# First attention: side work cut into one-bank tiles at four places of a unit, projections moved ahead of a block's maxima, a ring of four banks for the first group

### What does this kernel compute?

```python
qkv = jnp.einsum('bsi,oi->bso', x, w_qkv)
q, k, v = (to_heads(t) for t in jnp.split(qkv, 3, axis=-1))    # 16 heads of 8
logits = jnp.einsum('bhsd,bhtd->bhst', q, k) / math.sqrt(8)
logits = jnp.where(tril, logits, neg_inf)
probs = jax.nn.softmax(logits, axis=-1)
out = jnp.einsum('bhst,bhtd->bhsd', probs, v)
x = x + jnp.einsum('bsi,oi->bso', merge(out), w_out)
```

### What was edited?

The list of pairs becomes a list of single tiles. A block's projection is followed by two empty items and then its split (VectorE's part, an item of its own now); the next block's projection and split stand ahead of the maxima of the block before it. The items of a group are dealt out over four places of a unit: after the first scores, after the second scores, and two after the product with V. In the first group the tiles go round four banks (slots 0 and 1) and projections use slot 2; in later groups tiles alternate in the two banks of slot 2, as before. The mask's matmul follows its tile's matmul at once, where before it came after both matmuls of a pair.

```diff
-        A_PAIRS = [("qk", 0), ("v",)]
+        A_ITEMS = []
         for b_ in range(NB):
+            A_ITEMS += [("qk", b_), ("rest",), ("rest",), ("split", b_)]
+            if b_ == 0:
+                A_ITEMS += [("v",), ("rest",)]
             if b_:
-                A_PAIRS.append(("qk", b_))
-            A_PAIRS += [("max", i, u, hp) for i in range(4 * b_, 4 * b_ + 4) for u in range(b_ + 1) for hp in range(2)]
+                A_ITEMS += [("max", i, u, hh) for i in range(4 * b_ - 4, 4 * b_) for u in range(b_) for hh in range(4)]
+        A_ITEMS += [("max", i, u, hh) for i in range(12, 16) for u in range(NB) for hh in range(4)]
...
+        def items_beside(n, place):
+            at, of = 4 * n + place, 4 * len(A_UNITS)
+            return range(-(-len(A_ITEMS) * at // of), -(-len(A_ITEMS) * (at + 1) // of))
...
+        def bank_of(g, tile):
+            if g == 0:
+                return slot[tile // 2 % 2][:, 512 * (tile % 2):512 * (tile % 2) + 512]
+            return slot[2][:, 512 * (tile % 2):512 * (tile % 2) + 512]
...
+        def pe_item(pe, g, j):
+            item, par = A_ITEMS[j], g % 2
+            if item[0] == "max":
+                _, i, u, hh = item
+                b, tile = i // 4, tiles_before(g, j)
+                passed = [x[1] for x in A_ITEMS[max(j - 6, 0):j] if x[0] == "split"]
+                if u == 0 and hh == 0 and i % 4 == 0:
+                    pe.wait_ge(s["a_split"], START + NB * g + b + 1)
+                    pe.wait_ge(s["a_apart"], START + NB * g + b + 1)
+                if g == 0:
+                    if tile >= 4:
+                        pe.wait_ge(s["a_max"], START + tile - 3)
+                elif passed:
+                    pe.wait_ge(s["a_split"], START + NB * g + passed[-1] + 1)
+                    pe.wait_ge(s["a_max"], START + tile - 1)
+                else:
+                    pe.wait_ge(s["a_max"], START + tile - 1)
...
+                mm = pe.matmul(o[:, 0:width], QH[par][hh][:, 128 * i:128 * i + 128],
+                               KT[par][:, 512 * u:512 * u + width], start=True, stop=True)
+                if u == b:
+                    mm = pe.matmul(o[:, width - 128:width], ident_b[:, :], mask_qk[:, :],
+                                   start=False, stop=True, skip_group_check=True)
+                mm.then_inc(s["a_s1"], 1)
+            if item[0] == "qk":
+                b = item[1]
...
+                if g:
+                    pe.wait_ge(s["a_max"], START + tiles_before(g, j))
+                if b == 1:
+                    pe.wait_ge(s["a_vsb"], START + g + 1)
+                elif g == 0 and b:
+                    pe.wait_ge(s["a_split"], START + b)
...
@@ units, TensorE
                     if half:
+                        if g + 1 < A_GROUPS:
+                            for j in items_beside(n, 1):
+                                pe_item(pe, g + 1, j)
                         values(at)
...
                     if g + 1 < A_GROUPS:
-                        for j in pairs_beside(n, half):
-                            pe_pair(pe, g + 1, j)
+                        for place in ((0,), (2, 3))[half]:
+                            for j in items_beside(n, place):
+                                pe_item(pe, g + 1, j)
@@ units, ScalarE
-                        for j in pairs_beside(n, half):
-                            act_pair(act, g + 1, j)
+                        for place in ((0,), (1, 2, 3))[half]:
+                            for j in items_beside(n, place):
+                                act_item(act, g + 1, j)
@@ VectorE
-            if kind == "qk":
-                b = A_PAIRS[j][1]
+            if kind == "split":
+                b = A_ITEMS[j][1]
```

More of the change, by code:

```diff
@@ L1175, in build @@
         A_ALL = [(g, n) for g in range(A_GROUPS) for n in range(len(A_UNITS))]
-        A_PAIRS = [("qk", 0), ("v",)]
+        A_ITEMS = []
         for b_ in range(NB):
+            A_ITEMS += [("qk", b_), ("rest",), ("rest",), ("split", b_)]
+            if b_ == 0:
+                A_ITEMS += [("v",), ("rest",)]
             if b_:
-                A_PAIRS.append(("qk", b_))
-            A_PAIRS += [("max", i, u, hp) for i in range(4 * b_, 4 * b_ + 4) for u in range(b_ + 1) for hp in range(2)]
-        A_TILES = 2 * sum(pair[0] == "max" for pair in A_PAIRS)
+                A_ITEMS += [("max", i, u, hh) for i in range(4 * b_ - 4, 4 * b_) for u in range(b_) for hh in range(4)]
+        A_ITEMS += [("max", i, u, hh) for i in range(12, 16) for u in range(NB) for hh in range(4)]
+        A_TILES = sum(item[0] == "max" for item in A_ITEMS)
         A_TURN = {11: 0, 17: 1, 29: 2}
[L1186 to L1191, removed]
-        def tiles_before(g, j):
-            return A_TILES * g + 2 * sum(pair[0] == "max" for pair in A_PAIRS[:j])
+        A_LAST = [max(j for j, item in enumerate(A_ITEMS) if item[0] == "max" and item[1] // 4 == b) for b in range(NB)]
+        A_TURN_ALONE = {A_LAST[b] + 12: b for b in range(3)}
+        def items_beside(n, place):
+            at, of = 4 * n + place, 4 * len(A_UNITS)
+            return range(-(-len(A_ITEMS) * at // of), -(-len(A_ITEMS) * (at + 1) // of))
+        def tiles_before(g, j):
+            return A_TILES * g + sum(item[0] == "max" for item in A_ITEMS[:j])
+        def bank_of(g, tile):
+            if g == 0:
+                return slot[tile // 2 % 2][:, 512 * (tile % 2):512 * (tile % 2) + 512]
+            return slot[2][:, 512 * (tile % 2):512 * (tile % 2) + 512]
         def turn_beside(g, n):
@@ L1291, in sp_first @@
                                      .rearrange("a i t -> a (i t)")).then_inc(s["a_dma"], 16)
[L1293 to L1303, removed]
-                width = min(512, 128 * (i + 1) - 512 * u)
[L1305 to L1323, removed]
-                if kind == "qk":
[L1325 to L1335, removed]
@@ new lines, in pe_item @@
+        def pe_item(pe, g, j):
[15 more added lines that the diff above has]
+                    pe.wait_ge(s["a_max"], START + tile - 1)
+                width = min(512, 128 * (i + 1) - 512 * u)
+                o = bank_of(g, tile)
+                mm = pe.matmul(o[:, 0:width], QH[par][hh][:, 128 * i:128 * i + 128],
[6 more added lines that the diff above has]
+                b = item[1]
+                cols = slice(512 * b, 512 * b + 512)
+                if g:
[4 more added lines that the diff above has]
+                    pe.wait_ge(s["a_split"], START + b)
+                for e, w in enumerate((wq_rows, wk_rows)):
+                    mm = pe.matmul(slot[2][:, 512 * e:512 * e + 512],
+                                   w[:, 4 * g:4 * g + 4, :].rearrange("p h r -> p (h r)"), normed[:, cols],
+                                   start=True, stop=True)
+                mm.then_inc(s["a_qk"], 1)
+            if item[0] == "v":
+                pe.wait_ge(s["a_split"], START + NB * g + 1)
+                for k in range(NCH):
+                    mm = pe.matmul(slot[2][:, 32 * k:32 * k + 32], normed[:, k * 128:k * 128 + 128],
+                                   wv_cols[:, 32 * g:32 * g + 32], start=True, stop=True)
+                mm.then_inc(s["a_v"], 1)
@@ L1346, in pe_first @@
             pe.wait_ge(s["ln_done"], START + NB)
-            for j in range(len(A_PAIRS)):
+            for j in range(len(A_ITEMS)):
                 if j in A_TURN_ALONE:
@@ L1351, in pe_first @@
                     pe_turn(pe, A_TURN_ALONE[j])
-                pe_pair(pe, 0, j)
+                pe_item(pe, 0, j)
             def scores(at, half):
@@ L1359, in scores @@
                     pe.wait_ge(s["a_exp"], START + 2 * at + half - 1)
+                else:
+                    pe.wait_ge(s["a_max"], START + A_TILES)
                 if k == 0 and half == 0:
@@ L1436, in pe_first, with act_item @@
             project(NB * A_GROUPS - 1)
-        def act_pair(act, g, j):
-            kind = A_PAIRS[j][0]
+        def act_item(act, g, j):
+            kind = A_ITEMS[j][0]
             if kind == "qk":
-                b = A_PAIRS[j][1]
+                b = A_ITEMS[j][1]
                 m = NB * g + b
@@ L1465, in act_first @@
             act_norm(act, LN_A)
-            for j in range(len(A_PAIRS)):
+            for j in range(len(A_ITEMS)):
                 if j in A_TURN_ALONE:
                     act_turn(act, A_TURN_ALONE[j])
-                act_pair(act, 0, j)
+                act_item(act, 0, j)
             def take_output(last):
@@ L1491, in act_first, with dve_item @@
                     if g + 1 < A_GROUPS:
-                        for j in pairs_beside(n, half):
-                            act_pair(act, g + 1, j)
+                        for place in ((0,), (1, 2, 3))[half]:
+                            for j in items_beside(n, place):
+                                act_item(act, g + 1, j)
             take_output(NB * A_GROUPS - 1)
[L1496 to L1499, removed]
+        def dve_item(dve, g, j):
+            kind, par = A_ITEMS[j][0], g % 2
```

(20 more changed lines are left out.)

### Where does the old version spend its time?

How to read it: one execution, slowest core, us unless ns; L and a number is a source line. 1 busy time by engine, 2 the same in 40 slices (tenths; PEclk the granted TensorE clock), 3 DMA queues, 4 the chain that set the end, 5 groups by cost and what they waited for, 6 DMA issues and landing times. The chain is left out here.

```text
span 6544.4 us, 186553 instructions
## 1 busy us (share of the span) xinstructions
PE 5755.6 (88%) x76063; PEld 3951.0 (60%) x76063; DVE 4565.4 (70%) x6115; ACT 3404.7 (52%) x4021; POOL 4279.6 (65%) x2122
## 2 busy tenths in 40 slices
PE   6888887888888888889999999999688888888887
PEld 3444446666667666656555555554476666666665
DVE  4445427888888888856556556552588888888886
ACT  1234355666666666623444444434466666666664
POOL 1000008878887888715777777778788878788884
PEclk6789898999999999989999999999899999999999
DMA  0000002222222222200000000000122222222221
GB/s 24 1 1 2 2 16 63 70 67 74 63 70 64 68 64 67 62 12 1 1 1 1 1 1 1 1 1 1 50 61 74 64 68 64 68 67 67 59 68 47
DMA packets 188334, 254.69 MB, mean 39 GB/s; under 512 B 60828, under 2 KB 81816, under 8 KB 187288
## 3 DMA queue, kind: packets, MB, share of 16 engines
q1 hardware_dynamic: 187416, 242.03, 14.2%
HBM read 38.98 MB, written 1.57 MB: 6 GB/s over the span
## 5 line engine op out<-in xcount | busy, mean ns | idle before, releaser
L2075 POOL TENSOR_TENSOR XB<-XB,Pb 128x1024 f32<-128x1024 f32 x448 | 1070.4, 2389 | 338.3 <-ACT Pb L2035 297.5
L908 POOL TENSOR_TENSOR sin_qk<-raw_qk,rot 128x512 f32<-128x512 f32 x768 | 998.3, 1321 | 87.4 <-ACT raw_qk L816 53.7
L2085 DVE TENSOR_REDUCE b_pmax<-slot 128x1 f32<-128x512 f32 x1024 | 653.5, 683 | 325.0 <-PE slot L1822 323.9
L2035 ACT ACTIVATE Pb<-slot 128x1024 f32<-128x1024 f32 x512 | 502.6, 1024 | 702.2 <-PE slot L1933 649.4
L924 POOL TENSOR_TENSOR rot_out<-rot_out,sin_qk 128x1024 f32<-128x1024 f32 x192 | 605.3, 3153 | 392.0 <-DVE rot_out L982 391.1
L941 POOL TENSOR_TENSOR inv_norm<-norm2c,minus_half 128x16 f32<-128x16 f32 x192 | 665.9, 3468 | 169.1 <-DVE norm2c L1083 168.6
L530 PE MATMUL slot<-w_hi,x_hi 128*128 128x512 f32 x1152 | 544.6, 473 | 70.2 <-POOL w_lo L899 46.8
L781 ACT ACTIVATE qT<-slot 128x1024 f32<-128x1024 f32 x192 | 197.2, 1027 | 739.9 <-PE slot L537 739.9
L937 POOL TENSOR_TENSOR inv_norm<-norm2c,minus_half 128x16 f32<-128x16 f32 x192 | 559.2, 2913 | 0.0
L706 PE MATMUL slot<-kT,qT 64*32 64x64 f32 x24576 | 336.7, 231 | 215.8 <-issue 215.6
L1513 DVE TENSOR_REDUCE part_max<-slot 128x1 f32<-128x512 f32 (+3 forms) x640 | 360.7, 605 | 237.4 <-PE slot L1316 123.2
(11 more groups left out here) (213 smaller groups left out, 13253.2 us busy)
## 6 DMA issues: line engine op xcount, KB each, us to landing
VW<-V SPq DMA_DIRECT2D x1152, 128.0 KB
VW<-V SPq DMA_DIRECT2D x768, 64.0 KB
w_raw<-in_Wqkv SPq DMA_DIRECT2D x36, 512.0 KB, 3.7
Wo<-in_Wo SPq DMA_DIRECT2D x12, 512.0 KB, 4.2
W<-in_W SPq DMA_DIRECT2D x12, 341.0 KB, 3.3
consts<-in_shape_constants SPq DMA_DIRECT2D x1, 2436.5 KB, 8.9
QH<-rows_dram SPq DMA_DIRECT2D x128, 2.0 KB
QB<-rows_dram SPq DMA_DIRECT2D x128, 2.0 KB
```

What stands on the lines that cost most here:

```text
L908: ins = pool.tensor_tensor(dst[:, :, x, :], src[:, :, 1 - x, :], tab, ALU.mult)
L2035: act.activation(Pb[:, at % B_RING, :], slot[n % 2][:, :], ACT.Exp).then_inc(s["b_exp"], 1)
L2075: pool.tensor_tensor(b_sum[:, window % 2, :], Pb[:, (at - 1) % B_RING, :] if k == 1 else b_sum[:, window % 2, :], Pb[:, at % B_RING, :], A ...
L2085: dve.tensor_reduce(b_pmax[:, n // 2, u:u + 1], o[:, 512 * x:512 * x + 512], AX.X, ALU.max)\
```

### How fast was the old version?

| | us |
|---|---|
| time, median of 3 runs (6538.56 to 6565.61) | 6553.5 |
| the profiled execution's own time | 6546.16 |
| its span | 6544.4 |
| TensorE busy in the span | 5755.6 (88%) |
| VectorE busy | 4565.4 (70%) |
| ScalarE busy | 3404.7 (52%) |
| GpSimd busy | 4279.6 (65%) |
| the first attention's first score matmul and last score matmul begin | 216.8 and 941.4 |

### Faster or slower?

Change in run time: -1.6%.

The changed kernel takes 6446.3 us (median of 4 runs, 6441.98 to 6452.24) against 6548.6 us of the kernel before (4 runs, 6538.56 to 6565.61); the ratio is 0.9842, 95% interval 0.9818 to 0.9865. The profiled execution took 6452.24 us, its span is 6450.4 us.

What follows compares the result with a forecast made beforehand. TensorE was taken to bound the first attention, with a two-bank loop with VectorE while the first maxima run alone. Terms 14 + 14 + 40 + 12 + 15 + 10 = 105 us, so 6553 - 105 = 6448 us, range 6405 to 6505.

Steps and rivals of the forecast that it cites:

- The ring: 14 us for full pairs: First group's maxima alone: four banks let VectorE reduce back to back, 48 pairs below the diagonal saving 0.29 us each, 14 us.
- TensorE may stay at half clock alone: First group's maxima alone: TensorE may stay at half clock, limiting the four banks; low end of the gain about 50 us.
- The diagonal pairs: 14 us: First group's maxima alone: 32 diagonal pairs fall from about 1.7 us to what looks like 1.25 us, another 14 us.
- Tiles queued for VectorE during a projection: First group's maxima alone: up to four queued tiles to reduce during the next projection, about 4 us three times, 12 us.
- The waits for Q and KT, 40 of 48 us: Around projections: split about a unit behind its projection removes TensorE's waits for Q (35.6 us) and KT (12.1 us); 40 us taken.
- The evacuation's wait stays: Beside a projection: TensorE's 3.48 us wait for an exponential behind ScalarE's evacuation is not removed.
- The four places, 15 us: Units beside the scores: spreading tiles over four places shortens waits for maxima; steady units nearly full already, so 15 us.
- 10 us from a clock that falls less: TensorE's clock: it falls less after pauses, worth 10 us.
- The fear that a tile between scores and values would delay the loop of scores: Score loop: such tiles and projections where exponentials are due cost 1 us in each of 120 units; 6570 us, slower 0.02.
- a split that holds back the normalization: VectorE in the score loop: held in order at a split, it delays normalization; part of the 6570 us case, slower 0.02.

### Why the forecast of the time was right, and which of its steps was not

The forecast was 6448 us, the time is 6446.3 us, 102 us under the kernel before. The main cause of the gain is the loop between TensorE, which computes tiles of scores, and VectorE, which reduces them to maxima: it was made shorter in two ways. The first is the ring of four banks for the first group's tiles. With it alone undone, the stretch in which the first group's maxima run alone (from the first projection to the first scores) was 41.4 us longer (161.3 against 119.9 us); that takes in the tiles that the ring keeps ready during a projection. The second is the place of the mask. With nothing but each mask moved right behind its own tile, the kernel before lost 35.8 us of its length (12.0 us of them in that stretch, 23.8 us in the 120 units that have side work) and took 6507.7 us against 6545.2 us. The four places and the new order bring the rest; beside the units they do so only together. One path through the runs adds up to the 108.5 us that the two stretches lost: masks at once 35.8, ring and single items 48.8 (42.3 of it in the first group's stretch), four places with the old order nothing (0.2 us more), then the new order 24.1.

- **The ring: 14 us for full pairs, and its bound.** Right in kind, too small: the tiles below the diagonal took 24.4 us less than before (80.7 to 56.2 us, by the distances between the starts of reductions), 17.9 us of it by comparison with the ring undone. A pair of 512-column tiles was forecast to fall from 1.58 to 1.29 us, the length of two reductions in the kernel before. But reductions back to back follow each other by 0.60 us, so it fell to 1.20 us. The page "VectorE: DVE Perf Modes" of the Trainium skill, in its section on the TRN2 errata, gives 120 cycles plus the elements at 0.96 GHz for an operation out of PSUM, an estimate of 0.66 us for 512 columns. A single reduction took 0.69 us in the trace, and in a row they started 0.60 us apart; the measurements decide.
- **The clock: "TensorE may stay at half clock alone", limiting the ring.** It did not stay there, and where it was there it did not limit the ring. The granted clock was 0.52 before and 0.50 with the ring undone, the lower of the two levels nearly throughout, and 0.78 with the ring. TensorE was busy for 70% of the stretch before, 84% with the ring undone and 79% with it. But in the kernel with the ring and the old order VectorE reduced without a gap from 141 to 151 us, at the lower clock throughout, 0.60 us a tile. And two kernels with the ring and the old order had 0.69 and 0.78 and took 113.6 and 114.1 us from the first maxima to the first scores. So the banks close the loop up; a share of the higher clock in the 41 us is not seen.
- **The diagonal pairs: 14 us, counted in the first group alone.** There the diagonal tiles took 20.2 us less (46.3 to 26.1 us), with the moved mask and the ring together; the move of the mask alone shortened the stretch by 12.0 us. The same move beside the units, 96 diagonal pairs, was put at nothing, without a reason, and gave 23.8 us. This is the larger of the two misses. In a pair both masks stood behind the second matmul, and that one waits for its bank; so VectorE could not begin the first tile before the second had its bank.
- **Tiles queued for VectorE during a projection, 4 us on three occasions, 12 us.** About half came. With the ring undone VectorE idled 6.4 us ahead of each of two splits, with it 3.6 and 2.6 us, 6.6 us less in all. The third now stands ahead of all maxima, so nothing fills VectorE's time there, and it idled 14.1 us. In the kernel with the ring, two places and the old order all three occasions are there, with 3.7, 2.6 and 2.6 us, 10.3 us less than three times 6.4 us. The forecast did not see that the new order takes one of them away.
- **The waits for Q and KT, 40 of 48 us: this step failed.** It said that putting the split (VectorE's part of a projection, which writes Q and KT) a unit behind the projection removes TensorE's wait for GpSimd. Beside the units that wait (15.4 us) was replaced by one for the split itself (15.0 us), as VectorE had the split in its list behind a normalization that waits for TensorE: its data were there at 447.4 us and it began at 453.5 us. With the split one item earlier this wait was 1.5 us and the units took 563.0 in place of 584.8 us. The V projection's wait (12.1 us) did go. With all else in place the order was worth 24 us (6.7 in the first group's stretch, 17.4 in the units). The page "TensorE: Matmul & The Clock Gate" of the Trainium skill says under "Architectural detail" that VectorE's queue is strictly first in, first out. The trace agrees, with 6.1 us between data and start.
- **The evacuation's wait stays: right.** An exponential behind the evacuation held TensorE 3.48 us before and 3.48 us after.
- **The four places, 15 us.** Mis-sized, and not a term that stands by itself: 33.4 us with the new order (618.2 against 584.8 us), nothing with the old one (602.2 us both). Units without a projection are 0.21 to 0.24 us quicker with four places in either order; with the old order, TensorE's waits for Q rose from 6.4 to 41.4 us and ate it.
- **10 us from a clock that falls less.** The granted clock of the units is 0.91 after and 0.88 before; no run separates it from what else shortened them. Two of the kernels needed 602.2 us for the units at 0.91 and at 0.87.

So the sum came out near by errors that met: the order gave 24 of 40 us and the queued tiles 6.6 of 12, against 24 us of masks beside the units that had not been counted, and 44.6 us in the tiles of the first group in place of 28. The 2 us between forecast and time are luck beyond that: the part of the kernel behind the first attention's side work took 10.1 us longer in the changed kernel's trace with the same code, and spreads over 61 us in eight traces. The fear that a tile between scores and values would delay the loop of scores by 1 us a unit did not come true: units became quicker. The other half of it, a split that holds back the normalization, came the other way round: the normalization held back the split.

### What carries over to other kernels?

When work moves in one engine's list, look at what stands ahead of its successor in every other list: here a split that was ready waited 6 us behind a normalization, and one position earlier took 22 us off the units. In a ring of buffers, release each tile by its own last instruction; work for a tile that stands behind the next tile's wait ties two turns of the ring together. And undo the parts of a change in pairs as well as singly: beside the units, the order looked worth 17 us and the places 33 us, and both together were worth only 17.

### What did the runs show of the hardware?

- Reductions of 128x512 out of PSUM took 0.69 us one by one and followed each other by 0.60 us in a row, at either level of TensorE's clock.
- The granted clock from the first maxima to the first scores was 0.50 with two banks and 0.78 with four, though TensorE's busy share was not higher (84% and 79%). With four banks and the old order it was 0.69 in one kernel and 0.78 in another, over 113.6 and 114.1 us.
- The part of the kernel behind the side work of the first attention, the same code in eight kernels, took from 5648 to 5710 us, at a mean granted clock from 0.971 to 0.965, while stretches of the first attention with the same code agreed within 1.4 us. Why the clock differs is open. This spread bounds what a whole time can say of a change of this size.
